# Ternary weights prepared on GpSimd during the last attention steps, layer norm scales in two groups, and a per-partition maximum spread by TensorE transposes

### What is the reference?

```python
def _layernorm(x, axis=-1, eps=1e-05):
    ...
    return (x - m) / jnp.sqrt(v + eps)
...
def _bitlinear(x, w_latent):
    scale = jax.lax.stop_gradient(jnp.clip(jnp.mean(jnp.abs(w_latent), axis=1, keepdims=True), 1e-05, None))
    tern = jnp.clip(jnp.round(w_latent / scale), -1.0, 1.0)
    w = w_latent + jax.lax.stop_gradient(tern - w_latent)
    return x @ (w * scale).T
h = _bitlinear(x, w_fc) + gate * (x @ v.T @ fast_b.T @ u.T)
r = jnp.maximum(h, 0.0)
return _bitlinear(r * r, w_proj)
...
x = x + _L0_xattn_ref(_layernorm(x, axis=-1), ctx_1024, ctx_1024)
x = x + _L0_ffn_ref(_layernorm(x, axis=-1), L0_ffn_fast_b, ...)
x = x + _L1_xattn_ref(_layernorm(x, axis=-1), ctx_1024, ctx_1024, ...)
x = x + _L1_ffn_ref(_layernorm(x, axis=-1), ...)
```

### What does the change do?

VectorE's work on the weights moves up by a step where it can. `row_scales(0)` is now at the end of step 28, `row_scales(1)` and `small_parts` at the end of step 29, the layer norm scales of tiles 0 to 27 at the end of step 30, `low_parts` and the new `largest_scale` at the end of step 31. GpSimd does `ternary` in steps 29 and 30, and the root of the layer norm by a power of 0.5 for the two groups of tiles (28 and 4 columns). Groups 0 to 4 are turned in step 30, the eight ternary groups in step 31, two at a time. The maximum over partitions comes from two transposes in place of `partition_all_reduce`. The scales of tiles 28 to 31 are computed in the feed-forward's block.

```diff
+def layer_norm_powers(nc, pool, m, turn, lo=0, hi=TILES):
+
+    pool.wait_ge(m.ln_steps, LN_STEPS * (turn - 1) + LN_VAR)
+    nc.gpsimd.tensor_scalar(m.lnw[:, 5, lo:hi], m.lnw[:, 4, lo:hi], LN_EPS, None, ALU.add).then_inc(m.ln_eps, 1)
+    pool.wait_ge(m.ln_eps, turn - 2)
+    nc.gpsimd.tensor_tensor(m.lnw[:, 5, lo:hi], m.lnw[:, 5, lo:hi], m.half[:, lo:hi], ALU.pow).then_inc(m.ln_sqrt, 1)
...
@@ attention, vector @@
+                if isinstance(t.it, int) and t.n == TILES - 4:
+                    wts.row_scales(weights, 0)
                 if isinstance(t.it, int) and t.n == TILES - 3:
-                    wts.row_scales(weights, 0)
                     wts.row_scales(weights, 1)
-                if isinstance(t.it, int) and t.n == TILES - 2:
-                    wts.small_parts(weights)
-                if isinstance(t.it, int) and t.n == TILES - 1:
-
                     dve.wait_ge(turned_ready, TILES)
                     dve.wait_ge(hi_ready, TILES)
                     dve.wait_ge(lo_ready, TILES)
                     dve.wait_ge(rot_steps, ROT_STEPS * TILES)
-                    wts.ternary(weights, 0)
-                    wts.ternary(weights, 1)
+                    wts.small_parts(weights)
+                if isinstance(t.it, int) and t.n == TILES - 2:
+                    dve.wait_ge(att_steps, ATT_STEPS * (TILES - TB))
+                    layer_norm_scales(nc, dve, m, 3, 0, TILES - TB)
+                if isinstance(t.it, int) and t.n == TILES - 1:
                     wts.low_parts(weights)
+                    wts.largest_scale(weights, ps_misc)
 
             steps(dve, step, TILES, RB, AHEAD, 1)
             dve.wait_ge(att_steps, ATT_STEPS * TILES)
-            layer_norm_scales(nc, dve, m, 3)
             wts.hidden_bound(weights)
@@ attention, gpsimd @@
                 if POOL_OUT == 0 and t.plus(-1).inside():
                     add_out(t.plus(-1))
+                if isinstance(t.it, int) and t.n == TILES - 2:
+                    layer_norm_powers(nc, pool, m, 3, 0, TILES - TB)
+                if isinstance(t.it, int) and t.n in (TILES - 3, TILES - 2):
+                    if t.n == TILES - 3:
+                        pool.wait_ge(turned_ready, TILES)
+                        pool.wait_ge(rot_steps, ROT_STEPS * TILES)
+                    wts.ternary(pool_weights, t.n - (TILES - 3))
                 if t.plus(5).inside():
                     rotate(t.plus(5))
...
-            wts.largest_scale(pool)
@@ attention, scalar (tensor alike) @@
-                    if isinstance(t.it, int) and t.n == TILES - 1 and e == WEIGHTS_AT:
+                    if isinstance(t.it, int) and t.n == TILES - 2 and e == WEIGHTS_AT:
                         wts.turns.scalar(act, 0, wts.LOW)
+                    if isinstance(t.it, int) and t.n == TILES - 1 and e % 2 and e < 8:
+                        wts.turns.scalar(act, wts.LOW + e - 1, wts.LOW + e + 1)
 
             steps(act, step, TILES, RB, AHEAD, 1)
-            wts.turns.scalar(act, wts.LOW, wts.LOW + 4)
-            layer_norm_roots(nc, act, m, 3)
-            wts.turns.scalar(act, wts.LOW + 4)
+            wts.turns.scalar(act, wts.LOW + 8)
@@ attention, tensor @@
             steps(pe, step, TILES, RB, AHEAD, 1)
-            wts.turns.tensor(pe, wts.LOW)
+            pe.wait_ge(maxlo_ready, TILES)
+            wts.turn_largest(pe, ps_misc)
+            wts.turns.tensor(pe, wts.LOW + 8)
@@ FirstWeights: ternary on nc.gpsimd in place of nc.vector, and @@
-    def largest_scale(self, pool):
-
-        pool.wait_ge(self.vec, self.ready["size"])
-        self.nc.gpsimd.partition_all_reduce(self.relu_size[:, 1:2], self.relu_size[:, 0:1], P, RED.max).then_inc(self.size_all, 1)
+    def largest_scale(self, c, bank):
+
+        nc, size = self.nc, self.relu_size
+        c.eng.wait_ge(self.size_turned, 1)
+        c.link(nc.vector.tensor_reduce(size[0:1, 1:2], bank[0:1, 0:P], AX.X, ALU.max))
+        self.ready["wide"] = c.link(nc.vector.tensor_copy(self.size_wide[:], size[0:1, 1:2].broadcast_to([1, P])))
+        c.eng.wait_ge(self.size_turned, 2)
+        c.link(nc.vector.tensor_copy(size[:, 1:2], bank[:, 0:1]))
+
+    def turn_largest(self, pe, bank):
+
+        nc = self.nc
+        pe.wait_ge(self.vec, self.ready["size"])
+        nc.tensor.transpose(bank[0:1, 0:P], self.relu_size[:, 0:1], self.m.ident32[:]).then_inc(self.size_turned, 1)
+        pe.wait_ge(self.vec, self.ready["wide"])
+        nc.tensor.transpose(bank[:, 0:1], self.size_wide[:], self.m.ident32[0:1, 0:1]).then_inc(self.size_turned, 1)
@@ ternary_ffn @@
         def _(act):
-            act.wait_ge(m.ln_steps, LN_STEPS * 3)
...
+            act.wait_ge(m.ln_steps, LN_STEPS * 4)
             steps(act, step, B, 2, 2, 0)
-            layer_norm_roots(nc, act, m, 4)
+            layer_norm_roots(nc, act, m, 5)
...
+            layer_norm_powers(nc, pool, m, 4, TILES - TB, TILES)
             steps(pool, step, B, 2, 0, 0)
...
+            layer_norm_scales(nc, dve, m, 4, TILES - TB, TILES)
             steps(dve, step, B, 2, 1, 1)
```

More of the change, by code:

```diff
@@ L252, in attention @@
         c_dram = A["ctx_1024"].rearrange("b (t p) d -> b p t d", p=P)
-        CONSTS = 14
+        CONSTS = 15
         ATT_STEPS = 5
@@ L466, in _ @@
                                              pattern=[[-sign, P]], channel_multiplier=sign))
+            link(nc.gpsimd.memset(m.half[:], 0.5))
             link(nc.gpsimd.memset(wts.gw_raw[:], 0.0))
             link(nc.gpsimd.memset(m.gate_bias[:], 0.0))
+            pool_weights = Chain(pool, wts.tern_steps)
             def rotate(t):
@@ L658, in step @@
                         exp_unit(t, e)
-                    if isinstance(t.it, int) and t.n == TILES - 1 and e == WEIGHTS_AT:
+                    if isinstance(t.it, int) and t.n == TILES - 2 and e == WEIGHTS_AT:
                         pe.wait_ge(max_done, NM * TILES)
                         wts.turns.tensor(pe, 0, wts.LOW)
+                    if isinstance(t.it, int) and t.n == TILES - 1 and e % 2 and e < 8:
+                        wts.turns.tensor(pe, wts.LOW + e - 1, wts.LOW + e + 1)
             steps(pe, step, TILES, RB, AHEAD, 1)
-            wts.turns.tensor(pe, wts.LOW)
+            pe.wait_ge(maxlo_ready, TILES)
+            wts.turn_largest(pe, ps_misc)
+            wts.turns.tensor(pe, wts.LOW + 8)
 def rope_tables():
@@ L744, in __init__ @@
         self.loaded = {k: m.sem(f"w_{k}_loaded") for k in ("fc", "pj", "u", "v", "gates")}
-        self.vec, self.size_all = m.sem("w_vec"), m.sem("w_size_all")
+        self.vec, self.tern_steps = m.sem("w_vec"), m.sem("w_tern_steps")
+        self.size_turned = m.sem("w_size_turned")
+        self.size_wide = sb("size_wide", [1, P])
         self.ready = {}
@@ L773, in ternary @@
         nc, raw, size, tern = self.nc, (self.fc_raw, self.pj_raw)[which], self.sizes[which], self.tern[which]
+        c.eng.wait_ge(self.vec, self.ready["scales", which])
         for b in range(raw.shape[1]):
-            c.mark(nc.vector.tensor_scalar(raw[:, b, :], raw[:, b, :], size[:, 2, b:b + 1], MAGIC, ALU.mult, ALU.add))
+            c.mark(nc.gpsimd.tensor_scalar(raw[:, b, :], raw[:, b, :], size[:, 2, b:b + 1], MAGIC, ALU.mult, ALU.add))
         c.sync()
-        c.link(nc.vector.tensor_scalar(raw[:], raw[:], -MAGIC, 1.0, ALU.add, ALU.min))
-        self.ready["tern", which] = c.link(nc.vector.tensor_scalar(tern, raw[:], -1.0, None, ALU.max))
+        c.link(nc.gpsimd.tensor_scalar(raw[:], raw[:], -MAGIC, 1.0, ALU.add, ALU.min))
+        self.ready["tern", which] = c.link(nc.gpsimd.tensor_scalar(tern, raw[:], -1.0, None, ALU.max))
     def small_parts(self, c):
@@ L839, in list_turns @@
             for hb in range(0, HB, 4):
-                t.turn((vec, ready["tern", 0]), m.fc_w[:, k, hb * P:(hb + 4) * P],
+                t.turn((self.tern_steps, ready["tern", 0]), m.fc_w[:, k, hb * P:(hb + 4) * P],
                        [(i * P, tern_fc[:, hb + i, k * P:(k + 1) * P]) for i in range(4)])
         for hb in range(0, HB, 2):
-            t.turn((vec, ready["tern", 1]), m.pj_w[:, hb:hb + 2, :].rearrange("p n d -> p (n d)"),
+            t.turn((self.tern_steps, ready["tern", 1]), m.pj_w[:, hb:hb + 2, :].rearrange("p n d -> p (n d)"),
                    [((n * DC + d) * P, tern_pj[:, d, (hb + n) * P:(hb + n + 1) * P]) for n in range(2) for d in range(DC)])
@@ L874, in hidden_bound @@
         c.eng.wait_ge(self.turns.stored, self.GROUPS)
-        c.eng.wait_ge(self.size_all, 1)
         c.link(nc.vector.tensor_scalar(size[:, 2:3], size[:, 5:6], X_NORM / (P // RANK), X_NORM * X_NORM, ALU.mult, ALU.add))
@@ L1126, in step @@
                         low(t.plus(1))
+            layer_norm_scales(nc, dve, m, 4, TILES - TB, TILES)
             steps(dve, step, B, 2, 1, 1)
             dve.wait_ge(added, ADDS * B)
-            layer_norm_scales(nc, dve, m, 4)
+            layer_norm_scales(nc, dve, m, 5)
         @block.tensor
@@ L1346, in _ @@
         def _(act):
```

(16 more changed lines are left out.)

### Where does the old version spend its time?

The page is one execution under the profiler, slowest core; times in us unless marked ns, Lnnn a source line. Parts: engine busy times, 40 slices in busy tenths (PEclk is TensorE's granted clock), DMA queues, the critical chain, the costliest instruction groups (busy, mean ns, idle before and its releaser), DMA issues. The chain is left out here.

```text
span 1063.1 us, 19682 instructions
## 1 busy us (share of the span) xinstructions
PE 843.7 (79%) x6110; PEld 497.2 (47%) x6110; DVE 817.7 (77%) x1506; ACT 643.3 (61%) x1208; POOL 416.9 (39%) x384
## 2 busy tenths in 40 slices
PE   0178999999999984789988698499999997267566
PEld 0044555555555532355555453376666665122233
DVE  4676888888888785577888654648888888869887
ACT  4145877877877763656664264765555547268680
POOL 4734666667667110344454300333333330000056
PEclk9998999999999985899999889598998998579877
DMA  9335444444434300000000020000000000000013
GB/s 311 84 83 146 93 94 96 97 87 95 103 83 95 72 1 1 1 1 1 1 0 1 15 77 7 1 1 2 2 1 0 0 1 1 1 0 1 0 41 118
DMA packets 109573, 48.14 MB, mean 45 GB/s; under 512 B 73272, under 2 KB 104632, under 8 KB 109512
## 3 DMA queue, kind: packets, MB, share of 16 engines
q1 hardware_dynamic: 43464, 43.19, 14.4%
q10 hardware_dynamic: 66048, 4.20, 3.8%
HBM read 34.26 MB, written 12.58 MB: 44 GB/s over the span
## 5 line engine op out<-in xcount | busy, mean ns | idle before, releaser
L566 ACT ACTIVATE probs<-ps_exp,tile_scale 128x512 f32<-128x512 f32 x320 | 209.6, 683 | 84.6 <-PE ps_exp L627 80.8
L374 DVE TENSOR_REDUCE rowmax<-ps_max 128x2 f32<-128x256 f32 (+3 forms) x256 | 199.6, 806 | 26.3 <-PE ps_max L611 25.2
L609 PE MATMUL ps_max<-ks,qs 96*128 96x384 f16 (+3 forms) x512 | 132.0, 315 | 59.6 <-DMA ks<-scratch 52.5
L626 PE MATMUL ps_exp<-qs,ks 98*128 98x384 f16 (+3 forms) x512 | 137.7, 309 | 8.4 <-ACT probs L566 8.2
L1074 POOL TENSOR_TENSOR square<-relu 128x512 f32<-128x512 f32 x64 | 77.1, 1208 | 100.0 <-ACT relu L1042 95.7
L1594 ACT ACTIVATE gate_sb<-c_g,a_t 128x128 f32<-128x128 f32 x256 | 73.2, 369 | 62.0 <-PE c_g L1788 61.7
L611 PE MATMUL ps_max<-mask_qk,ident 128*128 128x128 bf16 x512 | 105.3, 228 | 0.0
L627 PE MATMUL ps_exp<-mask_kq,ident 128*128 128x128 bf16 x512 | 98.0, 223 | 0.0
L609 PEld LDWEIGHTS ps_max<-ks,qs 96*128 96x128 f16 x512 | 51.1, 101 | 93.8 <-issue 51.8
L640 PE MATMUL ps_out<-probs,vs 128*32 128x512 f32 (+3 forms) x1024 | 90.9, 450 | 2.6 <-issue 1.5
L626 PEld LDWEIGHTS ps_exp<-qs,ks 98*128 98x128 f16 x512 | 50.7, 99 | 89.5 <-issue 41.7
(11 more groups left out here) (341 smaller groups left out, 1944.4 us busy)
## 6 DMA issues: line engine op xcount, KB each, us to landing
scratch<-parts SPq DMA_DIRECT2D x32, 256.0 KB, 2.0
qs<-scratch SPq DMA_DIRECT2D x64, 128.0 KB, 3.4
c_sb<-in_ctx SPq DMA_DIRECT2D x8, 512.0 KB, 8.8
x_sb<-in_x SPq DMA_DIRECT2D x8, 512.0 KB, 8.8
vs<-in_ctx ACTq DMA_DIRECT2D x32, 128.0 KB, 3.9
ks<-scratch SPq DMA_DIRECT2D x32, 128.0 KB, 3.5
ks<-scratch SPq DMA_DIRECT2D x64, 64.0 KB, 3.3
out<-x_sb SPq DMA_DIRECT2D x8, 512.0 KB, 2.9
```

Of the source, the lines that this page charges most:

```text
L374: nc.vector.tensor_reduce(rowmax[:, t.slot2, :].rearrange("p (g i) -> p g i", i=QB)[:, 2 * h:2 * h + 2, i], ps_max[n % 2][:, :, 0:P * (i + ...
L566: nc.scalar.activation(probs[:, prob_slot(t, e), :], ps_exp[e % 2][:], ACT.Exp, scale=tile_scale[:, t.slot:t.slot + 1]).then_inc(exp_done, 1)
L609: nc.tensor.matmul(o, qs[0:MAX_AT, t.slot, g, P * i:P * (i + 1)], ks[0:MAX_AT, t.slot, g, 0:P * (i + 1)], start=True, stop=False)
L626: nc.tensor.matmul(o, ks[:, t.slot, g, P * j:P * (j + 1)], qs[:, t.slot, g, P * j:POS], start=True, stop=False)
```

### What were the times without the change?

| what | us |
|---|---|
| median of 3 runs (lowest, highest) | 1062.63 (1060.01, 1063.47) |
| the profiled execution | 1064.79 |
| its span in the trace | 1063.1 |
| VectorE busy in the span | 817.7 (77%) |
| GpSimd busy in the span | 416.9 (39%) |
| `small_parts` on VectorE, step 30 | 381.28 to 385.84 |
| the exponentials of tile 31 on ScalarE | 384.21 to 399.11 |
| groups 0 to 4 of the weights on TensorE | 388.86 to 393.50 |
| last product with the values of tile 31 ends | 399.80 |

### Did it help?

The kernel now needs 1.8% more time.

The changed kernel takes 1080.68 us (1078.97 to 1083.88, 4 runs) against 1061.32 us before (1058.76 to 1063.47): the ratio is 1.0178, 95% interval 1.0152 to 1.0204, so it is slower by 19 us. In the profiled executions the first norm of the feed-forward starts at 436.01 us in place of 417.31, 18.7 us later, which accounts for nearly all of it. The span of that execution grew by 14.9 us only, because its feed-forward took 184.0 us against 187.35 (up to the next layer norm, at 620.02 and 604.66 us).

A forecast was written before the change was run, and what follows sets the result against it. VectorE's program order, now hanging on GpSimd, was taken to set the end at the seam. Terms from step 29's end put the first norm at about 421 us, 3.5 later than 417.31; forecast 1066 us, range 1059 to 1071.

The forecast's parts named there:

- the chain: At the seam: `low_parts` waits behind tile 30's output, whose `add_out` follows GpSimd's 28-column power and second `ternary`; first norm about 421 us.
- VectorE's step 29: VectorE's work in step 29, ended at 372.92 us before; with `row_scales(0)` ahead, partly absorbed, forecast to end at 374.5.
- `row_scales` and `small_parts`: VectorE's other row scales and small parts, after step 29's earlier work: forecast to end at about 382 us.
- the tile's output and the first scale steps: On VectorE, output of tile 29 and the first five steps of the scales: 4 us, ending at 386.
- the 28-column power: GpSimd's power for 28 columns: about 6 us if it grows with columns, from 1015 ns for 4.
- the second `ternary`: GpSimd's three passes over 2048 columns behind the power: 7.5 us, half the two-operand rate's 15, leaving GpSimd free at 399.5.
- From there to the norm: From GpSimd free at 399.5 us through `add_out`, `low_parts`, transposes, tile 31's output, bound and four-column scales to about 421.
- the two transposes: Between `low_parts` and tile 31's output, on the way to the first norm: 1.3 us.
- The two failed steps: `row_scales` and `small_parts` on VectorE, ending at about 382 us, and GpSimd's second `ternary`, 7.5 us.
- way to a gain: GpSimd's power mostly fixed, one-operand passes under half the two-operand time: first norm near 413.5, 1059 us; chance of faster 0.2.
- the `ternary` that leaves VectorE: Ternary weights work in VectorE's step 31 at the seam: the change takes 10 us of it from VectorE.
- removed reduction wait: The 2.93 us wait for the reduction, between tile 31's layer norm and the bound: the change takes it from the end.

### Why the time rose by 19 us where 3 to 4 were forecast

The main cause is GpSimd's `ternary`. With it back on VectorE and all else of the change kept, the feed-forward's first norm came 12.7 of the 18.7 us back, and the time went from 1.0178 to 1.0081 of the kernel before. The power on GpSimd is most of the remainder: left out alone it gave 4.7 us back. With `ternary` on VectorE and no power the first norm stood at 416.94 us against 417.31 before the change; counted from a tile's statistics near 191 us, which come 1.3 us earlier in that run, it is 0.9 us late. The time of that kernel was 0.3 to 0.7% above the kernel before, and where that lies stays open.

The prediction had the direction (slower, with a chance of 0.43) and the chain: VectorE's list sets the end, `low_parts` stands behind tile 30's output, that behind GpSimd's power and second `ternary`. It put the first norm at 421 us; it came at 436.0. Its steps, one by one:

- It had VectorE's step 29 end at 374.5 us. It ended at 375.3.
- It had `row_scales` and `small_parts` end at about 382 us. They ended at 391.3. This step failed: it gave them 7.5 us, which is what they took in the kernel before, where GpSimd ran nothing long beside them. While GpSimd ran `ternary` on the first matrix, operations of 0.17 and 0.28 us took 4.47 and 3.52, and the stretch took 16.05 us; with `ternary` off GpSimd it took 7.34. So the hold is 8.7 us. It is shown to come from GpSimd's passes by themselves: one such pass of 7.1 us, which changes no value, put into the kernel before, stretched `small_parts` from 4.6 to 10.6 us and moved the first norm by 5.7 us.
- It gave the tile's output and the first scale steps 4 us; they took 4.1. It gave the 28-column power about 6 us by its columns; the power took 4.85, and 5.2 with the addition ahead of it.
- It gave the second `ternary` 7.5 us, half of what the two-operand rate gives, without a row that shows the half. It took 14.9. This is the mis-sized term. The full two-operand rate (621 ns for 256 columns, 2.4 ns per column) would have given 14.9 as well, but by chance, as the parts differ. Its three parts took 2.2, 7.1 and 5.4 us: only the first, multiply and add, lies near the estimate. The pass with a minimum takes 3.5 ns per column (7.1 us for 2048) and 0.93 with a multiplication in its place; the pass that writes bf16 takes 2.6 ns per column with a maximum or with a multiplication.
- From there to the norm it had about 21 us (399.5 to 421); measured are 20.3, from 415.69 to 436.01. Its 1.3 us for the two transposes stood on no row; VectorE's part around them took 1.1 (426.20 to 427.30).

The two failed steps are 8.7 and 7.4 us, 16.1 in all, where the forecast fell 15 us short; the other steps took about 1 us less than forecast. The prediction's way to a gain, a power of mostly fixed cost and one-operand passes that take less than half of the two-operand time, failed in both: the power grew with its columns, from 1.04 us for 4 to 4.85 for 28, and two of the three passes took more per column than the two-operand rate.

The prediction took the `ternary` that leaves VectorE for 10 us. In the kernel before it lasted 8.7 us, from this row to 397.68:

```profile
388.97 2.17 DVE L775 TENSOR_SCALAR fc_raw<-fc_raw,fc_size 128x256 f32<-128x256 f32 x8
```

The same numbers say why the change did not gain: taking `ternary` off VectorE saves 8.7 us there, and the hold of VectorE in `row_scales(1)` and `small_parts` gives back 8.7. Then comes the second `ternary` on the chain: between the end of the power and the start of `low_parts` VectorE needs 16.7 us, against 4.3 without it. So 8.7 for the hold, 12.4 for the wait and 5.4 for the power, less 8.7, make 17.8 of the 18.7 us; the other differences come to 0.9 us together.

The removed reduction wait of 2.9 us did show: with neither `ternary` nor power on GpSimd, tile 31's output to the first norm took 8.2 us, against 11.0 before (406.32 to 417.31). It was given back ahead of it: in that run the output started at 408.78 us instead of 406.32, behind the scales of tiles 0 to 27 and the transposes, which now lie in front of it.

The Trainium skill, on the page "SBUF — State Buffer", section "Who interferes with whom", says that `copy`, `cast` and `tensor_scalar` on VectorE can contend with GpSimd when their operands meet the conditions of a two-port mode, that an instruction with two inputs in SBUF contends with a GpSimd instruction that reads SBUF, and that `tensor_reduce` on trn2 never contends. The trace agrees: the scalar operation on two columns took 4.47 us and the product of two tensors 3.52, while the reduction over 2048 columns just ahead of them took 2.28 us under a GpSimd pass and 2.27 without one.

### What carries over to other kernels?

A free engine is not free work: before moving passes to GpSimd, price each by a row of the same operation and output type, and look at which engine's list stands behind it in program order. While such a pass runs, price VectorE's operations of a tensor with a scalar, or of two tensors in SBUF, not by their own length but by up to what is left of the pass; let VectorE do reductions or transposes out of PSUM then. In a trace, compare durations of the same line before and after, not only waits: a held operation shows as a long one.

### What did the runs show of the hardware?

- Holds end at different points. VectorE's operations of a tensor with a scalar ended with GpSimd's pass, within 0.1 us (382.08 and 382.07; 388.02 and 387.95 in the run with the extra pass). Those of two tensors came free earlier beside the long passes: `u_scaled` (128x128, two inputs) ended 1.6 us before the 5.38 us pass did (385.94 and 387.53), the 28-column one 2.6 us before the 7.11 us pass (407.69 and 410.24). With a multiplication in place of the minimum that pass took 1.92 us, and the 28-column one ended with it (400.13 and 400.10). Why the ends differ was not tested. The Trainium skill, on the page "SBUF — State Buffer", section "Terms", says that the port pair which VectorE and GpSimd share is held for the full instruction and that the loser fully blocks; the operations with a scalar agree, for those of two tensors beside the long passes the measurement is shorter, and it decides.
- Not every small operation is held. In the same run, with minimum and maximum replaced by multiplications, a transpose out of PSUM and a reciprocal of 16 columns took their usual 0.72 and 0.25 us inside a GpSimd pass from 400.19 to 405.59 us:

```profile
400.39 0.72 DVE L396 STREAM_TRANSPOSE att<-ps_out 128x512 f32<-128x512 f32 x1
401.14 0.25 DVE L402 RECIPROCAL att_rec<-att 128x16 f32<-128x16 f32 x1
```

- GpSimd's passes did not suffer in turn: in the changed kernel the pass that writes bf16 took 5.38 us while VectorE had operations waiting for it, and 5.37 us while VectorE was idle (408.94 to 417.23).
- On GpSimd, 2048 float32 columns took 1.90 us with add and multiply and 7.1 with add and minimum. The pass that writes bf16 took 5.4 us with a maximum and with a multiplication. On VectorE the passes with the minimum and the maximum took 1.23 us each in the kernel before. The Trainium skill, on the page "GPSIMD Engine Reference", section "Engine selection", calls one-input elementwise work on GpSimd "roughly line-rate"; the pass with add and multiply comes near that, those with a minimum or a bf16 output do not.
- The power of two tensors took 1.04 us for 4 columns and 4.85 for 28: from these two sizes I estimate 0.16 us a column and 0.4 us fixed.
